# Who subtracts the low part of h1 in the second part: POOL or DVE

## The chip, the cores and the metric

The kernel runs on one core of a Trainium2 chip. The metric is device time in microseconds for one execution of the whole program. The kernel before took 2416.91 us (median of 3 runs, 2415.93 to 2421.01). The engines are named as the profile names them: PE is TensorE, with PEld its weight loads, DVE is VectorE, ACT is ScalarE, POOL is GpSimd, and SP is SyncE, which issues most DMAs.

## The reference, cut to what matters

```python
x = x + gnn(layernorm(x), adj, adj, ...)       # graph messages, first part
def ffn(x):                                    # x: 128 x 128 x 256, E = 8 experts
    w = softmax(mean(x, axis=0) @ Wr + br)     # one weight per node and expert
    h = relu(bn(einsum('bfd,edh->bfeh', x, W1) + b1))   # layer 1
    h = relu(bn(einsum('bfeh,ehk->bfek', h, W2) + b2))  # layer 2
    y = einsum('bfeh,ehd->bfed', h, Wo) + bo            # layer 3
    return einsum('bfed,fe->bfd', y, w)
return x + ffn(layernorm(x))
```

All products run in a reduced-mantissa fp32 type. To keep fp32 accuracy each operand is split: its high part is a cast, its low part is the value minus the cast, and a product becomes three matmuls (weights high times data high, weights low times data high, weights high times data low).

## The kernel before, in words

The batch is cut into 32 groups of four; a group and one expert make a unit (256 units, u). A unit has 512 columns and two halves of 128 hidden rows, and each layer of a unit is 12 matmuls of 128x512.

The first part runs the graph messages group by group and, two groups behind, layers 1 and 2 of units 0 to 119; layer 2's results (z2) of these units are written to HBM. The second part begins at unit 120 when the last group's messages are done, and only then are the softmax weights known. It has 17 tiles (f) of 8 units (e): in each unit PE does layer 1 of unit u, layer 2 of unit u-2, layer 3 of unit u-3 and, from the third tile on, layer 3 of one unit whose z2 was put aside ("deferred"). Tiles 3 to 14 are a hardware loop with two tiles in its body, six passes; the first three and the last two tiles are written out. Nothing but semaphores ties the engines: each runs its own written-out program in order.

In the second part a unit goes like this. ACT applies batch norm and ReLU to layer 1's two PSUM halves and writes z1, a single buffer (L586). DVE casts z1 to h1h (L852) once layer 2 of unit u-2 has read the buffer of the same parity. POOL subtracts, h1l = z1 - h1h (L487). ACT may overwrite z1 only when h1l is made. PE reads h1h and h1l two units later. DVE's own list in a unit is: weigh a deferred z2d by the expert's weight (L895), cast it (L918), subtract its low part (L920), some adds of finished outputs (L925) or of the next group's low part (L844), the cast h1h, and for unit u-2 weigh z2 (L895), cast h2h (L905), subtract h2l (L907). h2h and h2l are single buffers, so the cast waits for layer 3 of the unit before.

Besides h1l POOL does two things per tile in the second part: it adds the bias mix to the residual rows x_in after its h1l of e = 5, and to x_def after its h1l of e = 7 (both L540). SP loads x_in at e = 1 and x_def at e = 5; DVE needs them one tile later. SP issues each z2d load when DVE has made the h2dl that frees its buffer.

At the start of the second part DVE also makes the softmax weights w_soft (L964) and the block of diagonals w_diag (L971), from which PE spreads the weights (L1174).

Of the kernel before, what the change touches and what calls it, by code (L numbers as in the profile page):

```python
# [5 lines left out]
ALU = mybir.AluOpType  # L6
ACT = mybir.ActivationFunctionType
AX_X = mybir.AxisListType.X
F32 = mybir.dt.float32
# [7 lines left out]
def adj_ffn_kernel(  # L17
# [30 lines left out]
    E = W1.shape[0]  # L48
# [23 lines left out]
    with ExitStack() as ctx:  # L72
        def sb(name, shape, dt=F32):
            return ctx.enter_context(nc.sbuf_tensor(name, shape, dt))

        def sem(name):
            return ctx.enter_context(nc.semaphore(name))
# [27 lines left out]
        z1 = sb("z1", [P, HW])  # L105
        h1h = sb("h1h", [P, 2, HW], F32R)
        h1l = sb("h1l", [P, 2, HW], F32R)
# [114 lines left out]
        s_h1h = sem("h1_hi_ready")  # L222
        s_h1l = sem("h1_lo_ready")
# [27 lines left out]
        def some(n, top=None):  # L251

            return not isinstance(n, int) or (0 <= n and (top is None or n < top))
# [22 lines left out]
        def first_unit(k, j):  # L276

            return k * (RING * 4) + (j * 4 - LAG * 4)

        def tile_of(k, j):  # L280

            return k * 2 + (j // 2 - 1)
# [168 lines left out]
        def _(pool):  # L451
# [32 lines left out]
            def split1_lo(u, par, z):  # L484

                pool.wait_ge(s_h1h, u + 1)
                nc.gpsimd.tensor_tensor(h1l[:, par], z[:], h1h[:, par].bitcast(F32),  # L487
                                        ALU.subtract).then_inc(s_h1l, 1)
# [7 lines left out]
            def sum_x2(s, j):  # L496

                pool.wait_ge(s_x2, s + 1)
                pool.wait_ge(s_acc, s + 1)
                nc.gpsimd.tensor_tensor(acc[:], acc[:], t_ring[:, j % 2].rearrange("p q d -> p (q d)"),  # L500
                                        ALU.add).then_inc(s_acc, 1)
# [35 lines left out]
            def residual(dst, done, loaded, n):  # L537

                pool.wait_ge(loaded, n)
                nc.gpsimd.tensor_tensor(dst[:], dst[:], bo_mix[:, None, :].to_broadcast([P, Q, D]),  # L540
                                        ALU.add).then_inc(done, 1)

            def tile(f, t, par, d):
                first = isinstance(f, int) and f == 0
                for e in range(E):
                    if first and e == 0:
                        sum_x2(NQ - 1, NQ - 1)
                    split1_lo(t * E + e, e % 2, z1)
                    if e == 5:
                        if first:  # L550
                            pool.wait_ge(s_bo, 1)

                        residual(x1_in[par], s_res, s_x1in[par],
                                 f * 8 + (16 - 8 * (1 - par)))
                    if e == 7 and d is not None:
                        residual(x1_def, s_resd, s_x1d, d * 16 + 16)

            full_tiles(pool, tile)


# [177 lines left out]
        def _(dve):  # L738
# [108 lines left out]
            def split1_hi(u, par, z):  # L847

                dve.wait_ge(s_z1, u * KC + KC)
                if some(u - 2):  # L850
                    dve.wait_ge(s_l2, u * KC - KC)
                nc.vector.tensor_copy(h1h[:, par], z[:]).then_inc(s_h1h, 1)  # L852

            def slot(k, j):
                s = k * RING + j
                u0 = first_unit(k, j)
                tn = tile_of(k, j) + 1
                for i in range(4):
                    if i == 1 and some(s + 2, NQ):
                        stats_done(0, s + 2)  # L860
                    if some(u0 + i):
                        split1_hi(u0 + i, i % 2, (z1, z1_odd)[i % 2])
                    if i == 1 and some(s + 2, NQ):
                        mean_var(0, mv1[:, j % 2])
                    if i < 2 and some(s):
                        add_out(s, j, i)
                    if i in (1, 2) and j % 2 == 1 and some(tn):
                        x_lo(tn, j // 2, i - 1, 5 + i)
                    if i == 0 and some(s + 2, NQ):
                        dve.wait_ge(s_x[(j + 2) % RING], ((s + 2) // RING) * 16 + 16 if isinstance(s, int)  # L870
                                    else (k + (j + 2) // RING) * 16 + 16)
                        stats(0, x_ring[:, (j + 2) % RING], s + 2)
                    if i == 1 and isinstance(s, int) and s == -1:
                        edges()
                    if i == 1 and some(s):
                        add_loop(s, j)
                        make_x1(s, j)
                    if i == 2 and some(s):
                        dve.wait_ge(s_x1, s + 1)
                        stats(1, x_ring[:, j % RING], s)  # L880
                        stats_done(1, s)
                    if i >= 2 and some(s + 1, NQ):
                        gate_logits(s + 1, j + 1, i - 2)
                    if i == 2 and some(s):
                        mean_var(1, mv2[:, j % 2])
                    if isinstance(s, int) and s == 0 and i == 1:
                        bn_first()
                    if isinstance(s, int) and s == 0 and i == 3:
                        bn_second()
# [49 lines left out]
            def tile(f, t, par, d):  # L939
                first = isinstance(f, int) and f == 0  # L940
                for e in range(E):
                    u = t * E + e
                    if d is not None:
                        split2_deferred(d, e)
                    if e in (1, 2) and d is not None and some(d - 1):
                        output_deferred(d - 1, e - 1)
                    if e in (3, 4) and not first:
                        output(f - 1, 1 - par, e - 3)
                    if e in (5, 6) and some(t + 1, NQ):
                        x_lo(t + 1, 1 - par, e - 5, 7)  # L950
                    if first and e == 1:
                        dve.wait_ge(s_logit, 1)
                        nc.vector.tensor_reduce(neg_max[:], bank[:, 6, 0:E], AX_X, ALU.max,
                                                negate=True).then_inc(s_soft, 1)
                    split1_hi(u, e % 2, z1)
                    if first and e == 0:
                        dve.wait_ge(s_featT, 1)
                        nc.vector.tensor_scalar(featT[:], bank[:, 5, 0:D], 1.0 / B, None,
                                                ALU.mult).then_inc(s_soft, 1)
                    if first and e == 1:  # L960
                        dve.wait_ge(s_expo, 1)
                        nc.vector.reciprocal(expo_inv[:], expo_sum[:]).then_inc(s_soft, 1)
                        dve.wait_ge(s_soft, 3)
                        nc.vector.tensor_scalar(w_soft[:], expo[:], expo_inv[:], None, ALU.mult).then_inc(s_soft, 1)  # L964
                        dve.wait_ge(s_soft, 4)

                        for i in range(2):
                            dve.wait_ge(s_x1st[i], NQ // 2 * 16)
                            dve.wait_ge(s_x2st[i], NQ // 2 * 16)
                        dve.wait_ge(s_wlo, NW + E)  # L970
                        nc.vector.tensor_tensor(w_diag[:], ident[:, None, :].to_broadcast([P, E, N]),  # L971
                                                w_soft[:, :, None].to_broadcast([P, E, N]),
                                                ALU.mult).then_inc(s_soft, 1)
                    if first and e == 2:
                        dve.wait_ge(s_bc, 1)
                        nc.vector.tensor_copy(w_bcast[:, 0:E // 2].rearrange("p e n -> p (e n)"),
                                              bank[:, 5, :]).then_inc(s_wb[0], 1)
                        dve.wait_ge(s_wT, 1)
                        nc.vector.tensor_copy(wT[:], bank[0:E, 7, 0:P]).then_inc(s_soft, 1)
                        dve.wait_ge(s_wb[0], 1)  # L980
                        dve.wait_ge(s_wb[1], 1)
                    if not (first and e < 2):
                        split2(u - 2, (e - 2) % E)
                    if first and e == 3:
                        dve.wait_ge(s_mix, 1)
                        nc.vector.tensor_copy(bo_mix[:], bank[:, 7, 0:D]).then_inc(s_bo, 1)
# [269 lines left out]
```

## Time and profile before

| what | us |
|---|---|
| median of 3 runs | 2416.91 |
| the profiled execution | 2418.9 |
| its span, first to last instruction | 2417.1 |
| PE busy | 2354.6 |
| DVE busy | 1835.7 |
| POOL busy | 1046.6 |
| ACT busy | 1042.0 |

The profiled execution has 1.8 us around its span. Busy time is a sum over the whole program; the first part ends near 907 us, and what the change can be worth is read from the second part alone. An engine's span on POOL is rough. A row's idle time in brackets says how long the engine had waited before it and what ended the wait; "issue" means that nothing in the profile explains the wait.

### The profile page before, as it was taken

What the parts mean: (1) busy time and instruction counts of PE and PEld (TensorE: products, weight loads), DVE (VectorE), ACT (ScalarE), POOL (GpSimd) and SP (SyncE); (2) the same over time, 40 slices, a digit from 0 to 9 for tenths busy, and PEclk for the clock granted to TensorE, in tenths of its full rate; (3) what the DMA queues carried; (4) which work ended last, traced back from release to release, by engine and by line L of the source; (5) the groups of instructions that cost most, each with busy time, mean ns of one, the idle gap of its engine ahead of it and who ended that gap; (6) DMA issues with size and microseconds to landing.
All of it is one profiled execution on the core that took longest, in us unless ns stands there. A gap on an engine that the chain in (4) does not pass through costs nothing.

```text
span 2417.1 us, 31769 instructions
## 1 busy us (share of the span) xinstructions
PE 2354.6 (97%) x10329; PEld 1891.2 (78%) x10329; DVE 1835.7 (76%) x2742; ACT 1042.0 (43%) x1567; POOL 1046.6 (43%) x612
## 2 busy tenths in 40 slices
PE   4899999999999999999999999999999999999998
PEld 2677777777777777888888888888888888888887
DVE  5766556665656655688888889888888888888876
ACT  2566666666666664433233232332332332233332
POOL 4666666666666654434223223223223223223333
PEclk7999999999999999999999999999999999999999
DMA  4343333344433332012222222222222222222221
GB/s 131 118 153 140 144 147 143 134 151 150 155 136 139 140 130 79 11 52 87 70 72 87 70 76 82 70 79 79 70 79 79 70 78 80 70 75 83 70 70 44
DMA packets 95490, 235.31 MB, mean 97 GB/s; under 512 B 8154, under 2 KB 48258, under 8 KB 95362
## 3 DMA queue, kind: packets, MB, share of 16 engines
q1 hardware_dynamic: 94066, 232.98, 27.6%
q8 instruction: 77, 1.26, 0.2%
q10 hardware_dynamic: 1296, 0.66, 0.1%
q14 instruction: 51, 0.42, 0.1%
HBM read 120.36 MB, written 113.25 MB: 97 GB/s over the span
## 4 chain that ended last, share of the span: by engine, by line
PE 93%; DMA 1%; ACT 1%; issue 0%; DVE 0%; SPq 0%; DVEq 0%; ACTq 0%
PE bank L1047 28%; PE bank L1049 28%; PE bank L1054 28%; PE bank L1036 4%; PE bank L1023 1%; PE bank L1132 1%; DMA x_in<-x_scratch 1%; PE bank L1039 1%; PE bank L1037 1%; ACT z L586 0%; SPq L316 0%; ACT t_ring L646 0%; DVE w_soft L964 0%; PE bank L1174 0%; PE bank L1156 0%
## 5 line engine op out<-in xcount | busy, mean ns | idle before, releaser
L586 ACT ACTIVATE z<-bank,bn_shift,bn_scale 128x512 f32<-128x512 f32 x904 | 698.5, 779 | 1028.4 <-PE bank L1054 979.9
L487 POOL TENSOR_TENSOR h1l<-z,h1h 128x1024 fp32r<-128x1024 f32 x196 | 524.9, 2678 | 1113.7 <-DVE h1h L852 1113.7
L1047 PE MATMUL bank<-h1h,w_hi 128*128 128x512 f32 x1024 | 411.3, 402 | 1.5 <-ACT z L586 1.5
L1047 PE MATMUL bank<-xh,w_hi 128*128 128x512 f32 x1024 | 400.1, 391 | 10.9 <-issue 5.0
L1049 PE MATMUL bank<-h1h,w_lo 128*128 128x512 f32 x1024 | 400.6, 391 | 0.0
L1049 PE MATMUL bank<-xh,w_lo 128*128 128x512 f32 x1024 | 398.9, 390 | 0.0
L852 DVE CAST h1h<-z 128x1024 fp32r<-128x1024 f32 x196 | 135.6, 692 | 294.8 <-PE bank L1054 287.9
L895 DVE TENSOR_TENSOR z<-z,w_bcast 128x1024 f32<-128x1024 f32 x136 | 338.0, 2485 | 10.9
L1054 PE MATMUL bank<-xl,w_hi 128*128 128x512 f32 x1024 | 316.9, 391 | 5.3 <-DVE xl L844 5.3
L1054 PE MATMUL bank<-h1l,w_hi 128*128 128x512 f32 x1024 | 315.5, 389 | 0.0
L905 DVE CAST h2h<-z 128x1024 fp32r<-128x1024 f32 x136 | 228.3, 1679 | 37.6 <-PE bank L1054 34.4
L1047 PEld LDWEIGHTS bank<-xh,w_hi 128*128 128x128 f32 x1024 | 192.5, 188 | 54.6 <-issue 11.1
L1054 PEld LDWEIGHTS bank<-xl,w_hi 128*128 128x128 f32 x1024 | 192.6, 188 | 45.8 <-DVE xl L844 5.7
L1054 PEld LDWEIGHTS bank<-h1l,w_hi 128*128 128x128 f32 x1024 | 192.2, 188 | 42.4
L1049 PEld LDWEIGHTS bank<-xh,w_lo 128*128 128x128 f32 x1024 | 192.6, 188 | 39.7
L1047 PEld LDWEIGHTS bank<-h1h,w_hi 128*128 128x128 f32 x1024 | 192.5, 188 | 38.9 <-ACT z L586 1.9
L1049 PEld LDWEIGHTS bank<-h1h,w_lo 128*128 128x128 f32 x1024 | 192.7, 188 | 36.8
L1047 PE MATMUL bank<-h2h,w_hi 128*128 128x512 f32 x544 | 211.8, 389 | 0.9 <-DVE h2h L905 0.9
L1049 PE MATMUL bank<-h2h,w_lo 128*128 128x512 f32 x544 | 211.6, 389 | 0.0
L487 POOL TENSOR_TENSOR h1l<-z_odd,h1h 128x1024 fp32r<-128x1024 f32 x60 | 151.1, 2519 | 105.8 <-DVE h1h L852 105.8
L809 DVE CUSTOM_DVE_ANT_0 prod<-h_ring,gate_w,gate_b 128x256 f32<-128x256 f32 x384 | 185.8, 541 | 5.7 <-DVE bn L784 5.4
L907 DVE TENSOR_TENSOR h2l<-z,h2h 128x1024 fp32r<-128x1024 f32 x136 | 183.2, 1347 | 4.7
(112 smaller groups left out, 3426.5 us busy)
## 6 DMA issues: line engine op xcount, KB each, us to landing
z_scratch<-z SPq DMA_DIRECT2D x120, 512.0 KB, 2.6
z2d<-z_scratch SPq DMA_DIRECT2D x120, 512.0 KB, 3.4
x_in<-x_scratch SPq DMA_DIRECT2D x49, 512.0 KB, 4.1
x_ring<-in_x_dram SPq DMA_DIRECT2D x32, 512.0 KB, 4.2
x_scratch<-x_ring SPq DMA_DIRECT2D x32, 512.0 KB, 3.4
x_scratch<-t_ring SPq DMA_DIRECT2D x32, 512.0 KB, 2.9
out_dram<-x_in SPq DMA_DIRECT2D x17, 512.0 KB, 5.9
x_def<-x_scratch SPq DMA_DIRECT2D x15, 512.0 KB, 5.2
```

The lines of the kernel that those rows point to most:

```text
L487: nc.gpsimd.tensor_tensor(h1l[:, par], z[:], h1h[:, par].bitcast(F32), ALU.subtract).then_inc(s_h1l, 1)
L586: return nc.scalar.activation(z, bank[:, b, :], ACT.Relu, bias=bn_shift[:, layer, i:i + 1], scale=bn_scale[:, layer, i:i + 1])
L809: ins = nc.vector.tensor_tensor_reduce(out=prod[:, n % 2], in0=h_ring[:, j % 2, q, :], in1=gate_w[:, g, :], scale=1.0, scalar=gate_b[:, g: ...
L852: nc.vector.tensor_copy(h1h[:, par], z[:]).then_inc(s_h1h, 1)
L895: return nc.vector.tensor_tensor(z, z, w_bcast[:, e:e + 1, :].to_broadcast([P, KC * Q, N]), ALU.mult)
L905: nc.vector.tensor_copy(h2h[:], z2[:, e % 2, :]).then_inc(s_h2h, 1)
L907: nc.vector.tensor_tensor(h2l[:], z2[:, e % 2, :], h2h[:].bitcast(F32), ALU.subtract).then_inc(s_h2l, 1)
L1023: ins = nc.tensor.transpose(bank[:, b, q * N:(q + 1) * N], x2_in[:, q, c * P:(c + 1) * P], ident[:])
L1036: nc.tensor.matmul(dst, matT[:], moving, start=True, stop=False)
L1047: nc.tensor.matmul(dst, w_at(w_hi, n, e, c, h), hi[:, rows], start=(first and c == 0), stop=False)
L1049: nc.tensor.matmul(dst, w_at(w_lo, n, e, c, h), hi[:, rows], start=False, stop=False)
L1054: ins = nc.tensor.matmul(dst, w_at(w_hi, n, e, c, h), lo[:, rows], start=False, stop=(last and c == KC - 1))
```

## The change

In the second part POOL no longer makes h1l. DVE makes it, in the instruction right behind its cast h1h, after waiting for that cast's own semaphore. POOL's program in the second part keeps the two residual adds per tile. The first part is as before, with POOL making h1l there.

```diff
@@ POOL, second part
                     if first and e == 0:
                         sum_x2(NQ - 1, NQ - 1)
-                    split1_lo(t * E + e, e % 2, z1)
                     if e == 5:
@@ DVE
+            def split1_lo(u, par):
+
+                dve.wait_ge(s_h1h, u + 1)
+                nc.vector.tensor_tensor(h1l[:, par], z1[:], h1h[:, par].bitcast(F32),
+                                        ALU.subtract).then_inc(s_h1l, 1)
@@ DVE, second part
                     split1_hi(u, e % 2, z1)
+                    split1_lo(u, e % 2)
```

DVE in the loop's first unit, before. h1h and h1l are the parts of unit u, z, h2h and h2l belong to unit u-2, z2d and h2dl to the deferred unit:

```order
L852 CAST h1h<-z 128x1024
L900 ISA
L895 TENSOR_TENSOR z<-z,w_bcast 128x1024
L902 REGISTER_ALU
L904 REGISTER_ALU
L905 CAST h2h<-z 128x1024
L907 TENSOR_TENSOR h2l<-z,h2h 128x1024
L895 TENSOR_TENSOR z2d<-z2d,w_bcast 128x1024
```

The same place now; the added lines move every later line of DVE's program down by five or six:

```order
L851 CAST h1h<-z 128x1024
L855 REGISTER_ALU
L856 TENSOR_TENSOR h1l<-z,h1h 128x1024
L905 ISA
L900 TENSOR_TENSOR z<-z,w_bcast 128x1024
L907 REGISTER_ALU
L909 REGISTER_ALU
L910 CAST h2h<-z 128x1024
L912 TENSOR_TENSOR h2l<-z,h2h 128x1024
L900 TENSOR_TENSOR z2d<-z2d,w_bcast 128x1024
```

One subtraction and one register step stand between the cast and the weighing; nothing else changes places.

DVE at the second unit of the second part, before:

```order
L852 CAST h1h<-z 128x1024
L962 RECIPROCAL expo_inv<-expo_sum 128x1
L964 TENSOR_SCALAR w_soft<-expo,expo_inv 128x8
L971 TENSOR_TENSOR w_diag<-ident,w_soft 128x1024
L852 CAST h1h<-z 128x1024
```

And now:

```order
L851 CAST h1h<-z 128x1024
L856 TENSOR_TENSOR h1l<-z,h1h 128x1024
L968 RECIPROCAL expo_inv<-expo_sum 128x1
L970 TENSOR_SCALAR w_soft<-expo,expo_inv 128x8
L977 TENSOR_TENSOR w_diag<-ident,w_soft 128x1024
```

The subtraction stands ahead of the three instructions that PE's spreading of the weights waits for.

POOL at the end of the loop's body (x_in and x_def are the residual rows of the two kinds of tiles), before:

```order
L487 TENSOR_TENSOR h1l<-z,h1h 128x1024
L539 ISA
L540 TENSOR_TENSOR x_in<-x_in,bo_mix 128x1024
L486 REGISTER_ALU
L487 TENSOR_TENSOR h1l<-z,h1h 128x1024
L486 REGISTER_ALU
L487 TENSOR_TENSOR h1l<-z,h1h 128x1024
L539 ISA
L540 TENSOR_TENSOR x_def<-x_def,bo_mix 128x1024
```

The whole of the loop's body but its first row, now:

```order
L539 ISA
L540 TENSOR_TENSOR x_def<-x_def,bo_mix 128x1024
L539 ISA
L540 TENSOR_TENSOR x_in<-x_in,bo_mix 128x1024
L539 ISA
L540 TENSOR_TENSOR x_def<-x_def,bo_mix 128x1024
```

Each residual add now waits for its own load alone, where it stood behind the h1l of its unit.

## Rows read from the trace of the kernel before

**Rows 1.** The page: busy time by engine, and the granted clock in slices

```profile
PE 2354.6 (97%) x10329; PEld 1891.2 (78%) x10329; DVE 1835.7 (76%) x2742; ACT 1042.0 (43%) x1567; POOL 1046.6 (43%) x612
...
PEclk7999999999999999999999999999999999999999
```

**Rows 2.** One loop pass by stage: us, busy us of each engine, clock, DMA

```profile
1308.10:1488.75 180.65, 180.17 (x817) 148.80 (x816) 159.29 (x125) 56.00 (x72) 54.36 (x21) 1.00 0.23 76
```

**Rows 3.** Waits in the loop, 1127 to 2213 us: total, times, longest

```profile
POOL h1l L487 <- DVE h1h L852: 765.3, 97, 9.0
...
DVE h1h L852 <- PE bank L1054: 100.0, 77, 1.4
...
PE bank L1047 <- issue: 5.0, 5, 1.6
```

**Rows 4.** Groups by form, 1100 to 2300 us: busy us, mean ns | idle

```profile
L895 DVE TENSOR_TENSOR z<-z,w_bcast 128x1024 f32<-128x1024 f32 x107 | 300.9, 2812 | 9.7
L487 POOL TENSOR_TENSOR h1l<-z,h1h 128x1024 fp32r<-128x1024 f32 x107 | 284.5, 2659 | 836.3 <-DVE h1h L852 836.3
...
L905 DVE CAST h2h<-z 128x1024 fp32r<-128x1024 f32 x106 | 169.8, 1602 | 17.7 <-PE bank L1054 14.6
...
L920 DVE TENSOR_TENSOR h2dl<-z2d,h2dh 128x1024 fp32r<-128x1024 f32 x106 | 129.9, 1225 | 3.6
L895 DVE TENSOR_TENSOR z2d<-z2d,w_bcast 128x1024 f32<-128x1024 f32 x106 | 129.2, 1219 | 0.0
```

**Rows 5.** Timeline of one unit: start us, us, engine, instruction [idle before, releaser]

```profile
1506.55 0.69 DVE L852 CAST h1h<-z 128x1024 fp32r<-128x1024 f32 x1 [1.32 <-PE bank L1054]
...
1507.33 2.39 POOL L487 TENSOR_TENSOR h1l<-z,h1h 128x1024 fp32r<-128x1024 f32 x1 [8.98 <-DVE h1h L852]
1507.37 3.43 DVE L895 TENSOR_TENSOR z<-z,w_bcast 128x1024 f32<-128x1024 f32 x1
...
1510.83 0.69 DVE L905 CAST h2h<-z 128x1024 fp32r<-128x1024 f32 x1
...
1513.35 0.78 ACT L586 ACTIVATE z<-bank,bn_shift,bn_scale 128x512 f32<-128x512 f32 x1 [6.02 <-PE bank L1054]
...
1517.70 0.39 PE L1047 MATMUL bank<-h2h,w_hi 128*128 128x512 f32 x1
...
1517.90 0.69 DVE L852 CAST h1h<-z 128x1024 fp32r<-128x1024 f32 x1 [1.40 <-PE bank L1054]
```

**Rows 6.** Timeline at the start of the second part

```profile
919.03 0.69 DVE L852 CAST h1h<-z 128x1024 fp32r<-128x1024 f32 x1 [2.75 <-PE bank L1054]
919.64 0.16 DVE L962 RECIPROCAL expo_inv<-expo_sum 128x1 f32<-128x1 f32 x1
...
919.83 2.39 DVE L964 TENSOR_SCALAR w_soft<-expo,expo_inv 128x8 f32<-128x8 f32 x1
...
922.19 0.61 PE L1054 MATMUL bank<-xl,w_hi 128*128 128x512 f32 x2
922.25 1.23 DVE L971 TENSOR_TENSOR w_diag<-ident,w_soft 128x1024 f32<-128x1024 f32 x1
...
923.53 1.98 PE L1174 MATMUL bank<-w_diag,ones 128*128 128x512 f32 x4 [0.73 <-DVE w_diag L971]
```

**Rows 7.** Timeline around a residual add, second tile of a pass

```profile
1555.13 3.38 POOL L540 TENSOR_TENSOR x_in<-x_in,bo_mix 128x1024 f32<-128x1024 f32 x1
1556.29 2.77 DVE L905 CAST h2h<-z 128x1024 fp32r<-128x1024 f32 x1
```

**Rows 8.** SP's timeline: the load of x_in in a tile from 1127 us

```profile
1135.08 0.33 SPq L389 DMA_DIRECT2D x_in<-x_scratch  x1
```

**Rows 9.** PE's timeline at two of the loop's five jumps back

```profile
1308.74 0.49 PE L1047 MATMUL bank<-xh,w_hi 128*128 128x512 f32 x1 [0.48 <-issue]
...
2033.97 0.49 PE L1047 MATMUL bank<-xh,w_hi 128*128 128x512 f32 x1 [1.56 <-issue]
```

**Rows 10.** Timeline of the tail: the last layer 3 begins

```profile
2405.79 0.50 PE L1047 MATMUL bank<-h2h,w_hi 128*128 128x512 f32 x1 [0.86 <-DVE h2h L905]
```

## The prediction

> **What bounds the kernel now.** I read the page first: PE is busy 97% of the span and its granted clock is at the upper level, 2.4 GHz, in every slice but the first [rows 1]. So the first question is whether PE waits for anything that the change touches. One pass of the second part's loop, 16 units, answers for the steady state: in 180.65 us PE is busy 180.17, DVE 159.29, POOL 54.36 [rows 2]. Then the waits of the whole loop [rows 3]: the reader is to see what isn't there. No PE row names h1l, h1h, h2h or z. The one PE row shown is "issue", 5.0 us in five waits. POOL waits 765.3 us for DVE and DVE 100.0 us for PE, so PE paces both. A unit lasts 180.65 / 16 = 11.29 us because it has 48 matmuls, and no unit's end moves unless PE waits less, or starts to wait.
>
> The groups by form show that DVE's load is inflated [rows 4]. The same weighing, same shape, takes 1.219 us on z2d and 2.812 us on z. The timeline of a unit shows why [rows 5]: POOL's h1l starts at 1507.33 and ends at 1509.72; DVE's weighing starts at 1507.37, lasts 3.43, and ends at 1510.80, 1.08 us after POOL. DVE stood still while POOL ran.
>
> **The change, part by part.**
>
> *The subtraction on DVE.* 136 more DVE instructions in the second part. DVE's subtraction of the same shape and types, h2dl, takes 1.225 us [rows 4], so that is the price of one. Taken alone it would put DVE at 159.29 / 16 + 1.23 = 11.18 us of an 11.29 us unit.
>
> *POOL's subtraction gone.* The weighing of z no longer meets POOL and should fall to z2d's 1.22. From the start of h1h to the end of the weighing a unit took 1510.80 - 1506.55 = 4.25 us [rows 5]; now it is 0.69 + 1.23 + 1.22 and some 0.06 of starts, 3.20. So the added instruction is paid for by the stall that leaves, with 1.05 us over, and DVE waits for PE 2.4 us before the next h1h where it waited 1.40. Averaged over all units, z and h2h lose (2.81 - 1.22) + (1.60 - 0.69) = 2.50 us, of which the two residual adds of a tile keep 2 x (2.77 - 0.69) / 8 = 0.52 [rows 4, 7]. Net of the new 1.23, DVE falls by 0.75 a unit, to 9.2 of 11.29 us. Worth on the path: nothing, since PE did not wait for DVE. The cover is PE's own 48 matmuls.
>
> *h1l is ready earlier.* It ended at 1509.72; now it ends at about 1506.55 + 0.69 + 0.03 + 1.23 = 1508.50. Its next user is ACT's ReLU of the following unit at 1513.35, and that waited for PE, not for POOL [rows 5]. Worth nothing either.
>
> A rule speaks against the change. The Trainium skill, Perfetto Trace Analysis, section Optimizing Scalar/DVE Operations, advises to take work off a saturated DVE, to ACT or even POOL, and adds that between DVE and POOL it might not help because they share a read port of SBUF. By its first half DVE stands at 11.18 of 11.29 us; by its second half it is the 9.2 worked out above. The rows of this case side with the second half (3.43 us beside POOL, 1.22 without).
>
> *The start of the second part.* Here alone PE waits for something that the change moves [rows 6]. DVE's w_soft, a tile of 128x8, took 2.39 us because POOL's h1l ran beside it; w_diag followed at 922.25 and ended at 923.48, and PE waited 0.73 us for it. Now: h1h ends at 919.72, h1l at about 920.98, the reciprocal (0.16) at 921.1, w_soft at about 921.3 (I price it like the reciprocal, the nearest small row), w_diag (1.23) at about 922.5. That is 1.0 us earlier, and ahead of PE, whose matmuls before it end at 922.80. PE's 0.73 goes and what is late next is PE itself. Bounds: at least 0 (w_soft stays at 2.39 for another reason), at most 0.73. I take 0.73. The same subtraction behind the first unit's and third unit's cast is hidden: the PE work that follows is not waiting for DVE there.
>
> *The residual adds move.* POOL's x_in add waited behind the h1l of e = 5; now it runs when its load lands, which SP issues near 1135 in a tile that begins at 1127 [rows 8]. So it meets DVE about six units earlier, and x_def's add in e = 5 to 6. Each may hold DVE as before, 2.08 us over the 0.69 cast [rows 7], and the unit has 2.4 us of idle time for it. h2h is wanted by PE 1517.70 - 1510.83 = 6.9 us after its cast starts [rows 5]. I take 0; bounds are 0 and what the second rival costs.
>
> *The jumps back.* At five jumps of PE's loop PE waits for "issue", 0.48 to 1.56 us each [rows 9], 5.0 in all [rows 3]. PE's program does not change, but the loads of z2d and x_in around the jump go out 1 to 2 us earlier, since h2dl does. I can't tell the sign: if all five waits go, -5.0; if all become the longest, 5 x 1.56 - 5.0 = +2.8. I take 0.
>
> *The tail.* The last layer 3 waits 0.86 us for the cast h2h [rows 10], which waits for layer 3 of the unit before. No h1l is made then: 0.
>
> **The sum.** The profiled execution: span 2417.1 - 0.73 = 2416.4, and with 1.8 us around it 2418.2 instead of 2418.9. That execution lies 2.0 above the median; on the median of 2416.91 the sum gives 2416.2 us.
>
> **The rivals.**
>
> 1. *DVE becomes the bound (slower).* If the weighing of z stays long for a reason of its own, DVE has 11.18 us of work in a unit, and its waits for PE, 100.0 us over 97 units or 1.03 a unit [rows 3], come on top if they can't shrink: 12.2 against 11.29, 0.9 x 96 looped units = +87, about 2503 us. For it: the naive sum. Against it: the end of the weighing sits 1.08 us behind POOL's end, and z2d takes 1.22. It decides once the weighing stays above about 2.3 us.
>
> 2. *The residual adds hit at a bad place (slower).* An add of 3.38 us [rows 7] that blocks DVE wholly, in a unit that also adds outputs, exceeds the 2.4 us of idle time by 1.0. If PE felt that each time, 32 adds (17 x_in, 15 x_def) give +32, about 2448 us. For it: POOL is no longer paced by h1l, and the adds land where DVE was alone. Against it: 6.9 us of slack for h2h, and the next unit takes the rest up. It decides only if two adds fall within one unit or two.
> The Trainium skill, SBUF — State Buffer, section Summary: rules for kernel authors, says that of DVE and POOL the one that issues second blocks fully until the first is done; the trace agrees, with the cast at 2.77 behind the add of 3.38.
>
> 3. *PE's jumps lose their waits (faster).* -0.73 - 5.0: 2411.2 us. For it: the waits differ from pass to pass while PE's work does not, so something outside PE sets them, and the loads around them move. Against it: nothing shows that the loads are that something.
>
> **How the numbers follow.** One side of 0.2% is 4.8 us, about what a measurement of this kernel tells from no change; its three runs span 5. The forecast, 2416.2 with its jumps anywhere between -3 and +2.8, has 84%, all of it within 0.2%. Rival 3 in full, or with other gains that I don't see, has 10%, and counts as faster. Rivals 1 and 2 have 3% each, and count as slower. The range goes from rival 3's 2411.2 to the forecast with the worst jumps, 2416.2 + 2.8 = 2419.0, and one microsecond more for the upper of the three runs: 2411 to 2420.
>
> **What the profile after would show.** Right: a weighing of z near 1.22 us in the groups by form, DVE's h1l near 1.23, DVE's busy time in a pass falling from 159.3 to about 147, its wait before h1h growing; no PE wait for DVE in the loop; PE's 0.73 before L1174 gone; residual adds in other units with DVE rows of 2.5 to 3.5 us beside them. Wrong: a PE row in the waits that names h1l, h2h or z, or a loop pass whose length differs from 181 us by more than the "issue" waits, or a weighing that stays long without POOL beside it.

## The result and the profile after

The changed kernel takes 2410.98 us (median of 9 runs, 2409.38 to 2413.83) where the kernel before, run beside it, takes 2416.09 (9 runs, 2414.96 to 2421.01). The ratio is 0.9978, with a 95% interval of 0.9968 to 0.9989. So the change gains 5.1 us. Forecast were 2416.2, and a range that began at 2411.0.

The profiled execution took 2412.44 us, its span 2410.6. The page of the kernel after, busy time by engine, and POOL in 40 slices:

```profile
PE 2353.6 (98%) x10329; PEld 1892.5 (79%) x10329; DVE 1735.4 (72%) x2878; ACT 1042.7 (43%) x1567; POOL 656.3 (27%) x476
...
POOL 4666666666666651000000000000001000000000
```

DVE has 136 instructions more than in [rows 1] and is busy 100 us less. POOL falls idle where the second part begins. PE's busy time moved by 1.0 us, so most of the 6.5 us by which the span shrank is time in which PE had waited.

Two loop passes of the kernel after (columns as in [rows 2]):

```profile
1306.45:1486.35 179.90, 179.90 (x817) 148.69 (x815) 144.67 (x141) 56.03 (x72) 11.58 (x4) 1.00 0.23 77
1486.35:1667.30 180.95, 180.17 (x817) 148.80 (x816) 144.89 (x141) 56.02 (x72) 11.05 (x4) 1.00 0.23 76
```

The first pass has PE busy from end to end; the second is longer by 1.05 us, and PE idle in it for 0.78. The pass in [rows 2] was of the second kind. The waits of the loop after, 1127 to 2213 us (total, times, longest):

```profile
POOL x_def L540 <- DMA x_def<-x_scratch: 658.3, 12, 55.8
POOL x_in L540 <- DMA x_in<-x_scratch: 353.1, 12, 30.2
DVE h1h L851 <- PE bank L1060: 165.0, 96, 3.8
...
PE bank L1053 <- issue: 0.8, 1, 0.8
```

PE still waits for no DVE instruction. Its "issue" row, 5.0 us in five waits before [rows 3], is one wait of 0.8. This is where most of the time came from.

The groups by form after, 1100 to 2300 us:

```profile
L900 DVE TENSOR_TENSOR z2d<-z2d,w_bcast 128x1024 f32<-128x1024 f32 x107 | 134.7, 1259 | 0.0
L900 DVE TENSOR_TENSOR z<-z,w_bcast 128x1024 f32<-128x1024 f32 x107 | 132.6, 1239 | 0.0
L856 DVE TENSOR_TENSOR h1l<-z,h1h 128x1024 fp32r<-128x1024 f32 x107 | 131.2, 1226 | 3.6
...
L910 DVE CAST h2h<-z 128x1024 fp32r<-128x1024 f32 x107 | 110.6, 1034 | 4.7
```

The weighing of z fell from 2.812 us [rows 4] to 1.239 and is now like that of z2d. The subtraction that DVE took over costs 1.226. One unit on DVE and ACT, which answers to [rows 5]:

```profile
1504.40 0.69 DVE L851 CAST h1h<-z 128x1024 fp32r<-128x1024 f32 x1 [0.27 <-PE bank L1060]
...
1505.12 1.23 DVE L856 TENSOR_TENSOR h1l<-z,h1h 128x1024 fp32r<-128x1024 f32 x1
1506.27 1.22 DVE L900 TENSOR_TENSOR z<-z,w_bcast 128x1024 f32<-128x1024 f32 x1
1507.52 0.69 DVE L910 CAST h2h<-z 128x1024 fp32r<-128x1024 f32 x1
...
1511.20 0.78 ACT L585 ACTIVATE z<-bank,bn_shift,bn_scale 128x512 f32<-128x512 f32 x1 [6.02 <-PE bank L1060]
```

From the start of h1h to the end of the weighing it is 1507.49 - 1504.40 = 3.09 us, where it was 4.25. The start of the second part, which answers to [rows 6]:

```profile
919.03 1.23 DVE L856 TENSOR_TENSOR h1l<-z,h1h 128x1024 fp32r<-128x1024 f32 x1
...
920.37 0.23 DVE L970 TENSOR_SCALAR w_soft<-expo,expo_inv 128x8 f32<-128x8 f32 x1
920.64 1.23 DVE L977 TENSOR_TENSOR w_diag<-ident,w_soft 128x1024 f32<-128x1024 f32 x1
...
921.47 0.61 PE L1060 MATMUL bank<-xl,w_hi 128*128 128x512 f32 x2
...
921.92 1.98 PE L1180 MATMUL bank<-w_diag,ones 128*128 128x512 f32 x4
```

w_soft fell from 2.39 to 0.23 us, w_diag ends at 921.87, and PE's wait ahead of L1180 is gone. Without it the start of L1180 follows the matmul before it by 0.23 us, where the same two stood 1.12 apart; the wait was worth 0.89.

**The account.** For PE's jumps I take, in all that follows, the same measure: from the start of the last matmul of the old pass to the start of the first of the new one, less the 0.227 us at which matmuls of this form follow each other. Summed over the five jumps this extra is 5.80 us before and 1.28 after: 4.52. The wait for w_diag gives 0.89. PE's matmuls ahead of L1180 end 0.72 us earlier (922.80 against 922.08), in the first part, which the change leaves alone. That is 6.13 of the 6.46 us between the two profiled executions (2418.9 and 2412.44). The medians differ by 5.1, so some of it is scatter, and the jumps carry the rest.

### The profile page after: what moved, and what is told of

Same layout as the page of the kernel before. It is cut to its first block, busy times and chain, and to the rows that moved or that the text cites. A ratio compares the mean times of both kernels' runs of the same rounds, so it can differ in the third digit from the quotient of the medians.

```text
span 2410.6 us, 31769 instructions
## 1 busy us (share of the span) xinstructions
PE 2353.6 (98%) x10329; PEld 1892.5 (79%) x10329; DVE 1735.4 (72%) x2878; ACT 1042.7 (43%) x1567; POOL 656.3 (27%) x476
## 4 chain that ended last, share of the span: by engine, by line
PE 94%; DMA 1%; ACT 1%; issue 0%; SPq 0%; DVE 0%; DVEq 0%; ACTq 0%
PE bank L1053 29%; PE bank L1055 29%; PE bank L1060 29%; PE bank L1042 4%; DMA x_in<-x_scratch 1%; PE bank L1029 1%; PE bank L1138 1%; PE bank L1045 1%; PE bank L1043 1%; ACT z L585 0%; SPq L316 0%; ACT t_ring L645 0%; PE bank L1162 0%; PE bank L1180 0%; DVE x_in L930 0%
## 5 line engine op out<-in xcount | busy, mean ns | idle before, releaser
L540 POOL TENSOR_TENSOR x_def<-x_def,bo_mix 128x1024 f32<-128x1024 f32 x15 | 41.1, 2742 | 816.8 <-DMA x_def<-x_scratch 816.8
L540 POOL TENSOR_TENSOR x_in<-x_in,bo_mix 128x1024 f32<-128x1024 f32 x17 | 51.5, 3029 | 546.6 <-DMA x_in<-x_scratch 516.4
L1053 PE MATMUL bank<-h2dh,w_hi 128*128 128x512 f32 x480 | 186.7, 389 | 0.0
L1055 PE MATMUL bank<-h2dh,w_lo 128*128 128x512 f32 x480 | 186.7, 389 | 0.0
```

The lines of the kernel that those rows point to most:

```text
L1053: nc.tensor.matmul(dst, w_at(w_hi, n, e, c, h), hi[:, rows], start=(first and c == 0), stop=False)
L1055: nc.tensor.matmul(dst, w_at(w_lo, n, e, c, h), hi[:, rows], start=False, stop=False)
```

## What sets PE's wait at a jump

The page of the kernel after counts the packets of each DMA queue; one of them (packets, MB, share of 16 engines):

```profile
q8 instruction: 77, 1.26, 0.2%
```

q8 carries instructions, 77 packets of 16 KB. Near each of PE's jumps there are three or more. Over the five jumps of ten profiled executions (those of the table below), PE went on 1.67 to 1.79 us (mean 1.76) after the second of these packets had landed, in all 32 jumps with a wait above 0.2 us. So "issue" here is a fetch of instructions, and what matters is when that fetch starts. In 19 of the 50 jumps it starts 2.93 to 2.96 us ahead of the time at which PE could have jumped, never earlier, and there PE waits 0.33 us at most. So 2.95 us ahead is taken below as the start of a fetch that nothing holds up.

That a jump costs a fetch is a rule of the Trainium skill, Runtime: NRT & Kernel Launch, section Instruction fetch mechanics: instructions come in blocks of 16 KiB, fetched one behind the other, and a taken branch to a target outside the present two-page window stops the engine until that page is fetched. The trace agrees in the packets' size and in PE's restart behind a landing. I had not weighed this rule in the prediction, where it would have given the "issue" rows their cause.

What moved the fetch? SP's loads around the first jump, before:

```profile
1301.78 0.34 SPq L393 DMA_DIRECT2D z2d<-z_scratch  x1
1302.79 0.33 SPq L326 DMA_DIRECT2D x_in<-x_scratch  x1
```

And after:

```profile
1298.73 0.34 SPq L393 DMA_DIRECT2D z2d<-z_scratch  x1
1299.73 0.33 SPq L326 DMA_DIRECT2D x_in<-x_scratch  x1
```

L326 loads x2_in, the next group's rows, which PE transposes for layer 1. The profile leaves the number out of a name, so this load reads like that of the residual rows (L389), which is another. PE can jump at 1308.10 before and at 1306.44 after, so the loads are issued 6.3 and 5.3 us ahead of the jump before, and 7.7 and 6.7 us ahead after. They gained 1.4 us on PE, since SP waits for h2dl, and DVE reaches h2dl earlier once POOL holds it no longer. The DMA engines' busy share (tenths) in 40 slices of 0.25 us, from 8.0 us ahead of the jump; before:

```profile
DMA  0000000020984959879355996520000000020000
```

After:

```profile
DMA  0000097996998777762242000000000020000000
```

The fetch that counts would start 2.95 us ahead, in the 21st slice. Before, both loads are still under way there: by the packets of the two loads, 408 to 520 KB of 1,024 were still to move at that time, over the five jumps. After, 56 to 80 KB were. The first strip is busy through the 27th slice, the second falls to 2 in the 19th and ends with the 22nd. The experiments ask whether the loads are the cause.

## The experiments

The extra of the five jumps and the start of the fetch that counts, worked out from the matmul starts and from q8's packets in each kernel's profiled execution. Starts are in us ahead of the time at which PE could have jumped:

| kernel | median us | ratio to before [95%] | profiled us | extra at 5 jumps | fetch starts ahead |
|---|---|---|---|---|---|
| before | 2416.09 | 1 | 2418.9 | 5.80 | 2.14, 2.06, 1.65, 0.97, 1.01 |
| b_again | one run | | 2420.71 | 5.47 | 2.22, 0.50, 2.09, 1.49, 1.92 |
| after | 2410.98 | 0.9978 [0.9968, 0.9989] | 2412.44 | 1.28 | 2.93, 1.97, 2.94, 2.94, 2.94 |
| after_again | 2411.84 | 0.9978 [0.9969, 0.9987] | 2413.27 | 1.44 | 2.95, 2.36, 2.20, 2.94, 2.93 |
| b_xin_behind | 2414.61 | 0.9985 [0.9976, 0.9994] | 2412.06 | 0.43 | 2.95, 2.95, 2.45, 2.94, 2.94 |
| a_xin_behind | 2411.63 | 0.9974 [0.9964, 0.9984] | 2413.78 | 0.42 | 2.94, 2.81, 2.95, 2.96, 2.91 |
| a_loads_late | 2416.61 | 0.9996 [0.9987, 1.0005] | 2414.09 | 3.08 | 2.42, 2.21, 2.25, 2.27, 1.91 |
| b_more_data | 2423.30 | 1.0022 [1.0012, 1.0032] | 2422.52 | 8.02 | 0.67, 2.12, 0.66, 1.14, 1.07 |
| a_first_tile | 2416.46 | 0.9995 [0.9986, 1.0004] | 2414.13 | 3.14 | 2.24, 2.15, 1.96, 2.11, 2.08 |
| a_but_first | 2412.96 | 0.9982 [0.9973, 0.9991] | 2412.96 | 0.18 | 2.94, 2.95, 2.94, 2.96, 2.95 |

A profile is one execution, and its jumps are those of that execution: some lie 2 to 3 us off the median of their kernel. So a kernel's worth is read from the ratio, and the table's last columns tell why.

### b_again and after_again: the two kernels once more

Neither has an edit.

> The kernel before unaltered, for a second profile of its five jumps: the waits sum to 3 to 6 us, and the fetch of the code behind the jump starts later than 2.9 us ahead of it in every pass, with data loads in flight at that time.

> The changed kernel unaltered, timed beside the two others: 2410.5 to 2411.5, and a second profile of its five jumps. Queue theory: their waits sum to under 1.3 us again, with the fetch of the code behind the jump starting 2.95 us ahead of it in most passes.

PE's waits by "issue" in the loop, b_again:

```profile
PE bank L1047 <- issue: 4.7, 5, 2.1
```

And after_again:

```profile
PE bank L1053 <- issue: 0.9, 3, 0.5
```

Five waits with 4.7 us against three with 0.9. Which jumps wait, and how long, differs from execution to execution. The extra is 5.47 us after 5.80 in the old loop, and 1.44 after 1.28 in the new one; the ratio of the changed kernel came out the same.

b_again also shows a cost of a long wait that the extra leaves out. Behind its longest wait the granted clock fell to its lower level, 1.2 GHz (the second line has the columns of [rows 2]; the clock is the third figure from the end):

```profile
1490.93 0.49 PE L1047 MATMUL bank<-xh,w_hi 128*128 128x512 f32 x1 [2.07 <-issue]
...
1492.00:1495.00 3.00, 3.00 (x9) 2.32 (x8) 2.80 (x3) 0.78 (x1) 0.00 (x0) 0.50 0.00 0
```

From the start of the first matmul behind this jump to that of the sixtieth after it PE took 15.35 us, where it took 13.73 behind the jump before 1852.24 in the kernel before: 1.62 us more. In the profiles of the kernel before and of the changed one the clock fell at no jump, so the account above holds none of it.

### b_xin_behind: the load of x_in behind the jump, POOL keeps h1l

```diff
-                    if e == 0 and some(t + 1, NQ):
+                    if e == (0 if isinstance(f, int) else 2) and some(t + 1, NQ):
```

This is the kernel before, but in the loop SP issues L326's load two units later.

> The kernel before, with POOL's h1l untouched; in the loop SP issues the 512 KB load of the next group's x2 at e = 2 instead of e = 0, so that at each jump back of PE only the z2d load is in flight, not both. Load theory (PE's wait at a jump lasts until the code behind the jump has been fetched, and that fetch gets through only when the data loads in flight end): the loads then end about 2 us earlier against the jump, the five 'issue' waits of PE fall from 5.0 us to under 1, and the time falls by 4 to 5 us, to about 2411.5, although nothing of the change is in it. POOL theory (the waits became short because POOL's subtractions and their code are gone): the waits stay at 5.0 us and the time at 2416.

The waits of the loop, 1127 to 2213 us, have no "issue" row of PE any more, only one of its weight loads:

```profile
POOL h1l L487 <- DVE h1h L852: 747.7, 96, 9.0
...
PEld bank L1047 <- issue: 1.4, 4, 0.5
```

POOL still makes h1l, and holds DVE as before; PE's waits at the jumps are gone with one load moved. At 2.95 us ahead of the jump 4 to 12 KB are still to move, and four of five fetches start on time. The time fell by 0.15% (0.06 to 0.24), which is 3.6 us and real, but less than the 5 us of the waits. The profiled execution (2412.06) shows them all gone and lies 2.5 below the median of its kernel; what the other executions have, no trace shows. So the direction is settled, the size to 2 us.

### a_loads_late: the changed kernel with both loads held back

```diff
+                        if e == E - 1 and par == 1 and not isinstance(f, int):
+                            sp.wait_ge(s_l2, t * (E * KC) + (E * KC - 4))
```

SP waits for PE's matmuls ahead of the last z2d load of a pass, so that both loads are issued late, while DVE keeps the subtraction.

> The changed kernel; in the second tile of each loop pass SP waits at e = 7 until layer 2 of unit u-2 is done before it issues the z2d load and behind it the load of the next group's x2. That is 5.2 us ahead of PE's jump, where the changed kernel issues them 7.8 and the kernel before 6.3 us ahead. Load theory: from issue to the end of the two loads took 5.1 us, then 1.0 us of fetch and 1.77 us until PE goes on: each jump waits about 2.5 us, 12 us over five jumps against under 1 now, time up by 9 to 13 us to 2420 to 2424, although DVE has h1l. POOL theory: no change, 2411.

SP's loads, 1300 to 1304 us:

```profile
1301.42 0.33 SPq L393 DMA_DIRECT2D z2d<-z_scratch  x1
1302.92 0.34 SPq L326 DMA_DIRECT2D x_in<-x_scratch  x1
```

And PE's waits:

```profile
PE bank L1055 <- issue: 2.3, 5, 0.7
```

All five waits are back, 2.3 us of them in this execution, and the gain is gone: 0.9996 can't be told from 1, and lies 0.18%, 4.4 us, above the changed kernel's ratio. In the profiled execution, which lies 2.5 us below its kernel's median, the extra is 1.8 us above the changed kernel's (3.08 against 1.28); what the jumps of the other executions cost, no trace shows. The size was less than the strict theory had it, by which PE waits until both loads have landed. With 772 to 824 KB still to move, more than before, the fetch was only 0.5 to 1.0 us late. So bytes in flight alone don't set the delay. Here x_in's load was issued closest to the jump, and most of its packets may have come behind the fetch; in what order the packets are served is not settled.

### b_more_data: one load more ahead of the jump

```diff
+                            if e == E - 1 and par == 1 and not isinstance(f, int):
+                                sp.dma_start(pad_in[:], x2_dram[bass.ds(t, 1), :, :]...).then_inc(s_pad, 16)
```

The kernel before with a third load of 512 KB, into a tile that nobody reads, ahead of the other two.

> The kernel before with one more 512 KB load at each loop pass, ahead of the z2d load of the second tile's e = 7, into a tile that nobody reads: three loads queued ahead of PE's jump instead of two. Queue theory (a revision of the load theory: the fetch of the code behind the jump is asked for 2.95 us ahead of the jump, and then waits behind the bytes of the data loads queued by then): about 0.5 MB more stands ahead of it, 1.3 to 2.0 us more at each of the five jumps, +6 to +10 us, 2423 to 2427. POOL theory: 2417, as nothing that PE, DVE or POOL does is changed.

SP's loads:

```profile
1300.98 0.33 SPq L431 DMA_DIRECT2D pad_in<-x_scratch  x1
1301.53 0.33 SPq L395 DMA_DIRECT2D z2d<-z_scratch  x1
1303.03 0.34 SPq L328 DMA_DIRECT2D x_in<-x_scratch  x1
```

PE's waits:

```profile
PE bank L1052 <- issue: 7.2, 5, 2.0
```

The waits grew from 5.0 to 7.2 us and the time by 0.22% (0.12 to 0.32), 5.3 us, a little under the 6 to 10 expected. Of the 5.3 the extra of the profiled execution gives 2.2. The clock gives 1.6 more: behind the wait that ends at 1672.35 it fell as in b_again, and 60 matmuls again took 15.35 us instead of 13.73. With 804 to 844 KB to move, the fetch began 0.66 to 2.12 us ahead. Taking a load away, holding loads back and adding one all moved PE's waits in the way of the theory, and PE's program was the same in all three.

### a_first_tile and a_but_first: the change in two parts

```diff
+                    if not first:                  # POOL
+                        split1_lo(t * E + e, e % 2, z1)
-                    split1_lo(u, e % 2)            # DVE
+                    if first:
+                        split1_lo(u, e % 2)
```

In a_first_tile DVE subtracts in the first tile of the second part alone; a_but_first is the reverse.

> The change in the first tile of the second part alone (8 units); in the other 16 tiles POOL subtracts as before. Both theories on the jumps: the loop is as before, its five 'issue' waits stay near 5.0 us. PE's wait for w_diag (0.73 us) goes. Time -0.7 to -0.9 us against the kernel before, about 2415.3. If the gain came from the start of the second part and not from the jumps it would be -5.

> The change in all tiles but the first. PE's wait for w_diag stays at 0.73 us, the jump waits fall as in the changed kernel, from 5.0 to about 1 us: -4.2 us against the kernel before, about 2412. Together with the run on the first tile alone it shows whether the two terms add up to the -5.1 measured.

In a_first_tile the wait for w_diag is gone (starts 0.23 us apart) and the five jumps wait, though for 2.3 us and not the 5.0 expected. PE's waits in its loop:

```profile
PE bank L1056 <- issue: 2.3, 5, 0.6
```

Its ratio, 0.9995, can't be told from 1, as 0.9 us can't. At 2.95 us ahead 388 to 472 KB were to move, as in the kernel before. In a_but_first the wait for w_diag stays (starts 1.11 us apart) and the jumps don't wait:

```profile
PE bank L1183 <- DVE w_diag L980: 0.7, 1, 0.7
```

Its ratio is 0.9982 [0.9973, 0.9991]. The two parts, 0.05% and 0.18%, make 0.23% beside the whole's 0.22%. So about four fifths of the gain come from the tiles behind the first, where I had priced everything but the jumps, rightly, at nothing.

With these two there are three profiles of each loop. The old one (before, b_again, a_first_tile) has an extra of 5.80, 5.47 and 3.14 us, the new one (after, after_again, a_but_first) of 1.28, 1.44 and 0.18. On the mean the jumps are worth 3.8 us; the 4.52 of the account is that of one pair.

### b_unrolled and a_unrolled: no jumps

```diff
-            with eng.Fori(0, (NS - 3) // 2) as g:
+            for g in range((NS - 3) // 2):
```

The second part's loop is written out, in the kernel before and in the changed one.

> The kernel before with the second part's loop written out: no jump on any engine, the same instructions in the same order, loads where they were. Both load theories: all five 'issue' waits go, -3.1 to -5.8 us by the two profiles of that loop so far, 2411 to 2414, with POOL's subtraction still beside DVE. POOL theory: waits of the same sum remain somewhere, 2417.

> The changed kernel with the second part's loop written out. Load theories: only what the changed kernel's jumps still cost goes, 0.2 to 1.3 us: 2410 to 2411 in units of the first measurement, and within 1 us of the written-out kernel before less 0.9 for w_diag. If the change had another gain than jumps and w_diag, the written-out pair would differ by more than 0.9 us.

The waits of b_unrolled, 1100 to 2300 us, have no "issue" row of PE at all; POOL and DVE run as before:

```profile
POOL h1l L487 <- DVE h1h L852: 761.8, 107, 7.9
...
DVE h1h L852 <- PE bank L1054: 120.5, 80, 1.6
```

In its start of the second part the other wait stays:

```profile
PE bank L1174 <- DVE w_diag L971: 0.7, 1, 0.7
```

b_unrolled takes 2411.90 us, 0.9975 [0.9964, 0.9985]: it has POOL's h1l in every unit and gains what the change gains. a_unrolled takes 2410.97, 0.9968 [0.9956, 0.998]. Between the two medians lie 0.93 us, about w_diag's wait (0.89), and the size that the prediction's sum had without jumps, 0.73. The ratios lie 0.07%, 1.7 us, apart and their intervals overlap, so the times alone don't show that nothing else is left. The traces do, for one execution of each: from the start of the first matmul on w_diag to that of the program's last matmul PE takes 1482.10 us in b_unrolled, with POOL's h1l, and 1482.12 in a_unrolled, with DVE's. In the kernels of the table the same stretch, less the extra of the five jumps, is 1482.3 to 1482.9, and 1484.5 and 1484.7 in the two executions whose clock fell. a_unrolled has the lowest ratio of all, but can't be told from the changed kernel.

### a_xin_behind: both edits

The edit of b_xin_behind in the changed kernel.

> The changed kernel with the load of the next group's x2 issued at e = 2 in the loop, behind the jump. Load theories: no jump wait is left, -0.2 to -1.3 us against the changed kernel, 2410 to 2411. POOL theory: no change.

No byte was still to move 2.95 us ahead of the jumps, and their extra fell to 0.42 us. The median of 2411.63 lies between the two of the changed kernel. Little was left to gain, and nothing can be told.

### best and best_all: a failed attempt

```diff
+        dump = sb("dump", [P, 1])
-            nc.scalar.activation(expo[:, 0:1], ones[:, 0:1], ACT.Exp)
+                    if first and e == 0:
+                        nc.scalar.activation(dump[:], ones[:, 0:1], ACT.Exp)
```

a_unrolled, with ACT's early exponential, which loads its table, moved behind the first unit's ReLUs. best_all has the first part's loop written out too.

> The changed kernel with the second part's loop written out and ACT's load of the exp table (1.28 us, which PE waited 1.46 us for at the start of the second part) moved behind the first unit's two pairs of ReLUs. Load theories: no jump waits, and 1.0 to 1.4 us less at the start of the second part: 2409.5 to 2410 where the changed kernel is 2411.

> As the run named best, with the first part's loop written out as well. PE's 'issue' waits at the first part's jumps, if there are any, go too: between 0 and 2 us less than best; if the longer program costs fetches of its own, more.

They took 2463.79 and 2463.42 us, ratios 1.0193 [1.0179, 1.0207] and 1.0192 [1.0179, 1.0206]: 53 us slower than a_unrolled. 1100 to 2300 us of best, columns as in [rows 2]:

```profile
1100.00:2300.00 1200.00, 1200.00 (x5312) 967.67 (x5311) 943.25 (x912) 364.16 (x468) 76.68 (x26) 1.00 0.23 75
```

The same stretch of a_unrolled:

```profile
1100.00:2300.00 1200.00, 1200.00 (x5444) 993.18 (x5443) 967.58 (x935) 373.98 (x481) 76.42 (x27) 1.00 0.24 76
```

PE is busy without a gap in both, at a granted clock of 1.00, and does 2.4% fewer matmuls in best. PE's wait for ACT that the moved load was to end, 1.46 us in a_unrolled, is gone, but a wait of 1.18 us for POOL's acc has come. PE's timeline in best:

```profile
1500.15 0.39 PE L1055 MATMUL bank<-h2h,w_hi 128*128 128x512 f32 x1
1500.38 0.40 PE L1057 MATMUL bank<-h2h,w_lo 128*128 128x512 f32 x1
1500.62 0.39 PE L1055 MATMUL bank<-h2h,w_hi 128*128 128x512 f32 x1
1500.85 0.40 PE L1057 MATMUL bank<-h2h,w_lo 128*128 128x512 f32 x1
1501.08 0.63 PE L1062 MATMUL bank<-h2l,w_hi 128*128 128x512 f32 x2
```

Four matmuls in 1501.08 - 1500.15 = 0.93 us, 0.233 each instead of 0.227. It was so in the first part too, ahead of the moved instruction. What differs there is the place of the tiles: the new tile takes 4 bytes of each partition, and every tile behind it stands 4 bytes further on. That is the likely cause, but it is argued and not shown: the tile and the moved instruction were not tried apart.

## Why the prediction was right and wrong, point by point

**What bounds the kernel: right.** PE paced everything, before and after; no PE row names h1l, h1h, h2h or z.

**The subtraction and the weighing: right.** Forecast were 1.225 us for h1l and 1.22 for the weighing; the trace has 1.226 and 1.239. DVE's busy time in a pass fell to 144.8, a little below the forecast of about 147: the cast h2h, which meets the residual adds, averages 1.034 us, so it keeps 1.034 - 0.69 = 0.34 a unit where I had left 0.52. DVE's relief was worth nothing on the path, as forecast, and DVE's wait for PE grew from 100.0 to 165.0 us. The first rival, DVE as the bound, did not come: the weighing has no length of its own beyond z2d's.

**The start of the second part: right.** w_soft at 0.23 us was the small row that I had priced it as, w_diag ended at 921.87 ahead of PE's 922.08, and 0.89 us went where I took 0.73. a_first_tile shows that wait gone alone, and the medians of the two unrolled kernels differ by 0.93.

**The residual adds: right.** Two of them after:

```profile
1134.26 3.28 POOL L540 TENSOR_TENSOR x_in<-x_in,bo_mix 128x1024 f32<-128x1024 f32 x1 [29.78 <-DMA x_in<-x_scratch]
...
1191.80 2.55 POOL L540 TENSOR_TENSOR x_def<-x_def,bo_mix 128x1024 f32<-128x1024 f32 x1 [54.26 <-DMA x_def<-x_scratch]
```

x_in's add now follows its load, which SP issued at 1130.40 us where it stood at 1135.08 before [rows 8], and it runs 60 us earlier than the add of the same tile did, at 1193.81. No unit of PE's became longer for it. The second rival did not come. The rule of the Trainium skill that it names (SBUF — State Buffer, section Summary: rules for kernel authors) has a condition that the prediction left out: DVE in a two-port mode, or with two inputs in SBUF beside a POOL instruction that reads SBUF. Behind 935 us every DVE instruction that began while one of POOL's ran was a cast or had two inputs in SBUF, and each was held: 165 before and 30 after, which ended 0.55 to 1.09 us behind POOL's.

**The jumps back: wrong.** This is the step that failed. I saw that the loads of z2d and x_in would go out earlier around the jump, and wrote that I could not tell the sign, so the term stood at 0 with bounds of -5.0 and +2.8. It measured -4.2 by the "issue" rows in which the term was stated (5.0 to 0.8) and -4.5 by the extra, close to the lower bound, and the third rival, 2411.2 us, was the case that came, at a chance of 0.1. I held against it that nothing shows that the loads cause the waits. But what pointed to it lay in the trace of before: the packets of q8, one of which lands 1.70 to 1.78 us ahead of each of PE's five restarts, and the packets of SP's two loads around its start. How early a fetch starts that nothing holds up, only the later runs show. Read so, the sign could have been told: the loads move 1.4 us away from the jump, 408 to 520 KB in flight become 56 to 80, and most of the wait goes.

**The numbers.** Forecast 2416.2, measured 2410.98, and the range began at 2411.0, a bound worked out from rival 3 with next to nothing below it. Rival 3 lies 5.7 us below the 2416.91 from which the forecast started; the change gained 5.1. But run beside it the kernel before took 2416.09, 0.82 less than in those three runs, and this carried the time just below the range. A bound that is a sum taken from a median of three needed room for that median's own scatter. The term of the jumps, taken as 0, is the larger part of the 5.2 us by which the forecast was too high.

**The tail: right.** No gain was found there. The account above leaves 0.3 us for it and for everything else.

## What to carry to other kernels

An "issue" wait of PE behind a loop's jump is a price to be read from the trace: look at the packets of the instruction queue, and at which data loads are in flight just ahead of the jump. A term whose sign can't be told is to be settled before it is set to 0, above all when its bound is larger than all other terms of the sum. And a change that is worth nothing on the path can still pay by when it lets other engines' loads go.

## What the runs showed of the hardware that I had not expected

- PE restarts 1.67 to 1.79 us after an instruction packet of 16 KB has landed (32 jumps of ten profiled executions), and that packet's start slips from 2.95 to as little as 0.5 us ahead of the jump when loads of 512 KB are being moved. The delay doesn't follow from the bytes alone: with about 800 KB to move it was 0.5 to 1.0 us in a_loads_late and 0.8 to 2.3 in b_more_data, and with 396 to 476 KB it was 0.7 to 2.45 in the five jumps of b_again. Why it differs stays open.
- Behind a wait of about 2 us at a jump the granted clock can fall to its lower level: it did so once each in b_again (wait 2.07 us) and b_more_data (1.97), at a cost of 1.62 us beside the wait, and at no other of the 50 jumps, that of b_more_data with an extra of 2.06 us among them. Seven of the eleven executions of b_more_data have a mean granted clock of 0.988 or 0.989, all nine of the changed kernel 0.990 or 0.991.
- A DVE instruction on 128x8 elements took 2.39 us beside a POOL subtraction [rows 6] and 0.23 without.
- In best every matmul of 128x512 took 0.233 us from start to start instead of 0.227, all program long and at the same granted clock, behind an edit that moved the operands' tiles by 4 bytes and one ACT instruction to another place. The cause stays open.
